# A graph layer with a mixture-of-experts block: a three-tile first chunk partly in plain fp32, a standing gate, and new places for splits and low sums

## What was changed

The first chunk gets three tiles, and a four-tile chunk stands later instead, so that only the first and the last have three. Only its pieces 0 to 7 are plain fp32; pieces 8 to 12 are split like all others, after all rows have been normalised, and the order of the statistics, deviations and row splits is new (`deviations_at`, `SPLIT_STEP`). VectorE's low sums of a chunk (`low_z`) come one piece later in its queue. In the gate product the 16 gate columns now are the weights and the rows move, so that the logits come out with the experts on partitions, and VectorE turns them by 32 x 32 squares. GpSimd starts on block 1's weights only when job 0 has ended. TensorE waits for a block's weights by bite: two of three ahead of the up product, the third ahead of the down product. In the one-tile job ahead of the last seven, the next job's input is prepared earlier and the three bites one step later, and the first gathered results are added only in the last two steps of job `HALF_2`. Declarations of buffers and semaphores are left out below.

```diff
@@ -25,7 +25,7 @@
 TILES = -(-N // P)
 NP = TILES * P
 WIDE = 4 * P
-FIRST = (0, 4, 8, 12, 16, 20, 23, 26)
+FIRST = (0, 3, 7, 11, 15, 19, 23, 26)
 CHUNKS = len(FIRST) - 1
 LAST = CHUNKS - 1
 
@@ -65,8 +65,9 @@
 ZERO_TO = 88
 SUB_AT = [30, 36, 42, 48, 54, 60, 66, 72, 78]
 
-WHOLE = tuple(range(PIECES))
-SPLIT_STEP = {u: u + 3 for u in WHOLE}
+WHOLE = tuple(range(8))
+SPLIT_STEP = {u: PIECES - 2 + max(u, 2 * u - 1) - max(0, u - 1) for u in WHOLE}
+AT_ONCE = 3
 WARM = 3
 TURN = 3
 GATHER = 8
@@ -87,7 +88,14 @@
 
 def rows_split_at(step):
 
-    return [u for u in range(PIECES) if SPLIT_STEP.get(u, u) == step]
+    return [u for u in reversed(range(PIECES)) if SPLIT_STEP.get(u, u) == step]
+
+
+def deviations_at(u):
+
+    if u < AT_ONCE:
+        return [u]
+    return [v for v in ((u, u + 1) if u == AT_ONCE else (u + 1,)) if v < PIECES]
 
 
 ROWS_SPLIT = [u for step in range(2 * PIECES) for u in rows_split_at(step)]
...
@@ -639,6 +650,8 @@
                         at, low_at = bite_at(bite)
                         split(into[:, at], into[:, low_at], raw_w[:, at], SUBS * n + bite + 1 - (SUB if n == BLOCKS - 1 else 0))
 
+
+            pool.wait_ge(s_chunk_down, HC)
             split_expert(1)
 
             pool.wait_ge(s_sorted_emptied, 16 * (ZERO_TO - ZERO_FROM))
@@ -765,13 +778,14 @@
 
             act.wait_ge(s_eps, 1)
             act.activation(small[:, 1:2], eps, ACT.Sqrt)
-            deviation(0)
             for u in range(PIECES):
+                for v in deviations_at(u):
+                    deviation(v)
                 norm(u)
-                if u + 1 < PIECES:
-                    deviation(u + 1)
+            for u in range(len(WHOLE), PIECES):
                 for v in rows_split_at(u):
                     high_xn(v)
+                high_adj(u)
             for q in range(1, CHUNKS):
                 for r in range(PIECES):
                     high_adj(q * PIECES + r)
@@ -812,10 +826,10 @@
                     at_least(act, s_chunk_down, k - 1)
                     at_least(act, s_chunk_product_low, k - 1)
                     act.activation(gT_h[b][:, 0:n * P], g[b][:, 0:n * P], ACT.Copy).then_inc(s_chunk_product_high, 1)
-                    if m == TURN and i + 1 < JOBS:
+                    if m == (0 if i == HALF_2 - 1 else TURN) and i + 1 < JOBS:
                         high_x(i + 1)
-                    if i == HALF_2 - 1 and 1 <= m <= SUB:
-                        high_bite(BLOCKS - 1, m - 1)
+                    if i == HALF_2 - 1 and 2 <= m < 2 + SUB:
+                        high_bite(BLOCKS - 1, m - 2)
                     if i == 0 and m == 2:
                         deviation2(LAST)
                         load_silu()
@@ -974,11 +988,15 @@
                 if m == 1:
 
                     dve.wait_ge(s_logit_parts, q + 1)
-                    pair = logit_bank(q)[:, 0:n * 2 * E].rearrange("p (t e) -> p t e", e=2 * E)
-                    dve.tensor_copy(e_last(logit_l[:, 0:n * E]), pair[:, :, E:]).then_inc(s_logit_low, 1)
-                    dve.wait_ge(s_logit_low, q + 1)
-                    dve.tensor_tensor(e_last(logit[:, 0:n * E]), pair[:, :, 0:E], e_last(logit_l[:, 0:n * E]),
-                                      ALU.add).then_inc(s_logit, 1)
+
+                    squares = logit_bank(q)[0:SQ, 0:n * P].rearrange("p (t k f) -> p k t f", t=n, k=P // SQ)
+                    for k in range(P // SQ):
+                        dve.transpose(logit_hl[k * SQ:(k + 1) * SQ, 0:n * SQ].rearrange("p (t f) -> p t f", t=n),
+                                      squares[:, k]).then_inc(s_logit_turned, 1)
+                    dve.wait_ge(s_logit_turned, P // SQ * (q + 1))
+                    parts = logit_hl[:, 0:n * SQ].rearrange("p (t f) -> p t f", t=n)
+                    dve.tensor_tensor(e_last(logit[:, 0:n * E]), parts[:, :, 0:E], parts[:, :, E:2 * E], ALU.add
+                                      ).then_inc(s_logit, 1)
                 if m == 2:
                     dve.wait_ge(s_logit, q + 1)
                     for j in range(n):
@@ -1008,16 +1026,15 @@
                         dve.tensor_tensor(tile8(before, t + j + 1), tile8(before, t + j), tile8(chosen, t + j),
                                           ALU.add).then_inc(s_before, 1)
 
-            stats(0)
-            mean_var(0)
-            inverse(0)
             for u in range(PIECES):
-                if u + 1 < PIECES:
-                    stats(u + 1)
-                    mean_var(u + 1)
-                    inverse(u + 1)
+                for v in deviations_at(u):
+                    stats(v)
+                    mean_var(v)
+                inverse(u)
+            for u in range(len(WHOLE), PIECES):
                 for v in rows_split_at(u):
                     low_xn(v)
+                low_adj(u)
             dve.wait_ge(s_consts_in, 16)
             dve.memset(tile8(before, 0), 0.0).then_inc(s_before, 1)
             for q in range(1, CHUNKS):
@@ -1026,7 +1043,7 @@
                     if q == 1:
                         for v in rows_split_at(PIECES + r):
                             low_xn(v)
-                    if r == 0:
+                    if r == 1:
                         low_z(q - 1)
                     if r == 3:
                         x1(q - 1)
@@ -1160,7 +1177,7 @@
 
                 q = i - HALF_2
                 count = 2 * tiles(i)
-                after = 2 if q == 0 else 0
+                after = HC - 2 if q == 0 else 0
                 done = [count * max(0, j - after) // (HC - after) for j in (m, m + 1)]
                 for n in range(*done):
                     add_y(2 * FIRST[q] + n)
@@ -1175,7 +1192,7 @@
                                       ).then_inc(s_chunk_product, 1)
                     if m == 0 and i not in (0, HALF_2):
                         chunk_y(i - 1)
-                    if m == TURN + 1 and i + 1 < JOBS:
+                    if m == TURN + 1 and i + 1 < JOBS and i != HALF_2 - 1:
                         low_x(i + 1)
                     if i == 1 and m == 0:
                         low_xT(LAST)
@@ -1226,8 +1243,11 @@
                         route_3()
                     if m == 5:
                         route_4()
-                if i == HALF_2 - 1 and 1 <= m <= SUB:
-                    low_bite(BLOCKS - 1, m - 1)
+                if i == HALF_2 - 1:
+                    if m == 1:
+                        low_x(i + 1)
+                    if 2 <= m < 2 + SUB:
+                        low_bite(BLOCKS - 1, m - 2)
                 if i >= HALF_2:
                     adds(i, m)
 
@@ -1345,14 +1365,12 @@
                 if q == 0:
                     pe.wait_ge(s_gate, 2)
                 pe.wait_ge(s_x1, 2 * q + 2)
-                for j in range(tiles_in(q)):
-                    at = logit_bank(q)[:, j * 2 * E:(j + 1) * 2 * E]
-                    for c in range(DC):
-                        start = zx_cols(q, c).start + j * P
-                        high, low = (x[:, start:start + P] for x in zx(q))
-                        hl = gate_hl[:, c * 2 * E:(c + 1) * 2 * E]
-                        pe.matmul(at, high, hl, start=(c == 0), stop=False, skip_group_check=True)
-                        mm = pe.matmul(at[:, 0:E], low, hl[:, 0:E], start=False, stop=(c == DC - 1), skip_group_check=True)
+                at = logit_bank(q)[0:2 * E, 0:tiles_in(q) * P]
+                for c in range(DC):
+                    high, low = (x[:, zx_cols(q, c)] for x in zx(q))
+                    hl = gate_hl[:, c * 2 * E:(c + 1) * 2 * E]
+                    pe.matmul(at, hl, high, start=(c == 0), stop=False, skip_group_check=True)
+                    mm = pe.matmul(at[0:E, :], hl[:, 0:E], low, start=False, stop=(c == DC - 1), skip_group_check=True)
                 mm.then_inc(s_logit_parts, 1)
 
 
@@ -1370,6 +1388,16 @@
                 if q and r == LOGITS_AT[q]:
                     logits(q - 1)
 
+            def weights_split(i, m, bites):
+
+                n = block_of(i)
+                if i != jobs_before(n):
+                    return
+                if i == HALF_2 and m == 0:
+                    pe.wait_ge(s_third_low, bites)
+                else:
+                    pe.wait_ge(s_weights_low, SUBS * n + SUB * (m // 2 - (i == HALF_2)) + bites)
+
             def chunk_up(i, m):
 
                 b, n, into = i % 2, tiles(i), half_of(block_of(i))
@@ -1377,13 +1405,8 @@
                 at_least(pe, s_chunk_product, i * HC + m - 1)
                 if i == 0 and m == 1:
                     pe.wait_ge(s_z_low, DC * CHUNKS)
-                if m % 2 == 0 and i == jobs_before(block_of(i)):
-                    if i < HALF_2:
-                        pe.wait_ge(s_weights_low, SUBS * block_of(i) + SUB * (m // 2 + 1))
-                    elif m == 0:
-                        pe.wait_ge(s_third_low, SUB)
-                    else:
-                        pe.wait_ge(s_weights_low, SUBS * block_of(i) + SUB * (m // 2))
+                if m % 2 == 0:
```

(9 more changed lines are left out.)

## What the kernel has to compute

```python
def _L0_gnn_ref(inp, adj, weight, bias):
    return jnp.matmul(adj, jnp.matmul(inp, weight)) + bias

def _L0_ffn_ref(x, gate_w, w1, w3, w2, sw1, sw3, sw2):
    ...
    logits = xf @ gate_w.T
    topk_w, topk_i = jax.lax.top_k(softmax(logits), 2)
    comb = jnp.zeros((t, 8)).at[jnp.arange(t)[:, None], topk_i].add(topk_w)
    for i in range(8):
        y = y + comb[:, i:i + 1] * _swiglu(xf, w1[i], w3[i], w2[i])
    return y + _swiglu(xf, sw1, sw3, sw2)

x = x + _L0_gnn_ref(_layernorm(x), adj, L0_gnn_weight, L0_gnn_bias)
x = x + _L0_ffn_ref(_layernorm(x), ...)
```

## Baseline

| what | value |
|---|---|
| median of 3 runs | 996.7 us (996.21 to 997.08) |
| the profiled execution | 996.98 us, span 995.2 us |
| granted TensorE clock | 1.00 |
| PE busy | 983.6 us, 99% of the span |
| DVE (VectorE) busy | 540.2 us, 54% |
| ACT (ScalarE) busy | 367.1 us, 37% |
| POOL (GpSimd) busy | 387.0 us, 39% |
| DMA | 131.38 MB, mean 132 GB/s |

### Its profile

How to read it: one execution, slowest core, us unless ns; L and a number is a source line. 1 busy time by engine, 2 the same in 40 slices (tenths; PEclk the granted TensorE clock), 3 DMA queues, 4 the chain that set the end, 5 groups by cost and what they waited for, 6 DMA issues and landing times.

```text
span 995.2 us, 14823 instructions
## 1 busy us (share of the span) xinstructions
PE 983.6 (99%) x5555; PEld 865.6 (87%) x5555; DVE 540.2 (54%) x1023; ACT 367.1 (37%) x595; POOL 387.0 (39%) x408
## 2 busy tenths in 40 slices
PE   9999999999999999999999999999999998999998
PEld 4488888889998888998989899998989897888898
DVE  5466675656646564444544554554545544555554
ACT  5534434344334343333333333333333342333332
POOL 0033243443453027735270826446170707523230
PEclk9999999999999999999999999999999999999999
DMA  9567778778733024442424345353423311322220
GB/s 354 155 209 241 238 213 259 248 223 248 228 143 111 1 69 144 140 99 59 117 80 91 121 129 172 94 174 80 107 81 74 112 38 40 100 63 64 64 65 33
DMA packets 109241, 131.38 MB, mean 132 GB/s; under 512 B 66320, under 2 KB 83984, under 8 KB 109168
## 3 DMA queue, kind: packets, MB, share of 16 engines
q1 hardware_dynamic: 98752, 99.60, 35.0%
q0 software_dynamic: 10416, 30.81, 8.7%
HBM read 92.11 MB, written 38.27 MB: 131 GB/s over the span
## 4 chain that ended last, share of the span: by engine, by line
PE 94%; DVE 3%; POOL 1%; ACT 1%; issue 1%; DMA 0%; POOLq 0%; DVEq 0%; ACTq 0%
PE bank L1394 44%; PE bank L1420 23%; PE bank L1304 18%; PE bank L1297 4%; PE bank L1323 2%; DVE adj_l L900 1%; DVE zx_l L909 1%; POOL W L613 1%; PE bank L1339 1%; PE bank L1355 1%; PE bank L1354 1%; PE bank L1362 0%; POOL W L611 0%; ACT zx_h L731 0%; DVE g L1174 0%
## 5 line engine op out<-in xcount | busy, mean ns | idle before, releaser
L1394 PE MATMUL bank<-xTc_h,W 128*128 128x512 f32 (+2 forms) x1488 | 457.2, 369 | 0.0
L1394 PEld LDWEIGHTS bank<-xTc_h,W 128*128 128x128 f32 x1488 | 276.4, 189 | 34.0
L1394 PE MATMUL bank<-xTc_l,W 128*128 128x512 f32 (+2 forms) x744 | 273.9, 368 | 0.0
L1174 DVE TENSOR_TENSOR g<-bank,sil 128x512 f32<-128x512 f32 (+2 forms) x186 | 116.4, 626 | 245.2 <-ACT sil L808 245.1
L1420 PE MATMUL bank<-W,gT_h 128*128 128x256 f32 x1302 | 243.2, 284 | 3.4 <-DVE gT_l L1187 3.4
L1420 PEld LDWEIGHTS bank<-W,gT_h 128*128 128x128 f32 x1302 | 210.9, 190 | 16.3 <-DVE gT_l L1187 7.5
L808 ACT ACTIVATE sil<-bank 128x512 f32<-128x512 f32 (+2 forms) x186 | 101.6, 546 | 324.9 <-PE bank L1394 324.9
L1304 PE MATMUL bank<-adj_h,xn_hl 128*128 128x512 f32 (+1 forms) x624 | 187.6, 375 | 3.2 <-DVE adj_l L900 3.2
L1420 PE MATMUL bank<-W,gT_l 128*128 128x256 f32 x651 | 183.9, 282 | 0.0
L1187 DVE TENSOR_TENSOR gT_l<-g,gT_h 128x512 fp32r<-128x512 f32 (+2 forms) x185 | 129.4, 700 | 82.0 <-ACT gT_h L814 82.0
L814 ACT ACTIVATE gT_h<-g 128x512 fp32r<-128x512 f32 (+2 forms) x185 | 107.6, 582 | 135.7 <-DVE g L1174 134.5
(11 more groups left out here) (118 smaller groups left out, 630.1 us busy)
## 6 DMA issues: line engine op xcount, KB each, us to landing
adj_raw<-adj_in SPq DMA_DIRECT2D x65, 512.0 KB, 4.3
raw_w<-experts_in SPq DMA_DIRECT2D x30, 768.0 KB, 4.4
adj_raw<-adj_in SPq DMA_DIRECT2D x26, 384.0 KB, 4.0
sorted_dram<-zrow POOLq DMA_DIRECT2D x54, 128.0 KB, 4.1
sorted_dram<-zrow POOLq DMA_DIRECT2D x20, 256.0 KB, 4.6
xt<-sorted_dram SPq DMA_DIRECT2D x64, 64.0 KB, 2.4
y_dram<-y_ring SPq DMA_DIRECT2D x8, 512.0 KB, 3.2
xt<-sorted_dram SPq DMA_DIRECT2D x64, 48.0 KB, 4.1
```

What stands on the lines that cost most here:

```text
L1174: dve.tensor_tensor(g[b][:, 0:n * P], bank[2 * b + 1][:, 0:n * P], sil[b][:, 0:n * P], ALU.mult).then_inc(s_chunk_product, 1)
L1394: mm = pe.matmul(dst[:, 0:n * P], w, moving, start=(k == 0), stop=(k == 3 * DC - 1))
```

## Measured

The kernel now needs 1.3% less time.

The changed kernel takes 983.83 us, median of 4 runs (983.47 to 984.19), against 996.58 us (996.21 to 997.08) before: a ratio of 0.9867 with a 95% interval of 0.9854 to 0.9881, 12.75 us less. The profiled execution took 984.13 us, with a span of 982.2 us.

A forecast was written before the change was run, and what follows sets the result against it. TensorE was taken to bound the kernel, so gains came from removing its work or waits for VectorE. Terms of 1.4 + 5 + 2.6 + 2.4 = 11.4 us gave 985.3 us, range 980 to 991.

The forecast's parts named there:

- First chunk: Start of the chunk stage: 4.9 us gained from columns, 3.5 us given back to squeezed normalisation, net about 1.4 us.
- Stalls in a shorter job 0: Strongest opposing case: normalisation at 3 us a pair plus VectorE stalls in job 0, ending at 1000 us; slower 0.04.
- Gate product: Logits: four wide products at 0.91 us replace sixteen narrow at 1.68 us per four tiles, saving 5 us.
- Low sums: Adjacency low half stops queueing behind the previous chunk's low sums: 2.6 us back of 3.2 us waited.
- Last block: Low product around the last block: 2.4 us back of 3.4 us waited, from later adds and waits by bite.
- Block 1's later split: Split moves off VectorE's busiest job, job 0, but stands before no TensorE wait: gains nothing.
- The 6.6 us of waits for VectorE: Over the whole kernel, TensorE was said to wait for VectorE only 6.6 us in all.

## Review

### Why the prediction came out right, with most of its terms off

The forecast was 985.3 us, between 980 and 991; measured were 983.83 us against 996.58 us. The direction and the sum held. The main cause of the gain is the chunk stage, in which TensorE multiplies the adjacency: it became 11.5 us shorter, 277.90 to 266.37 us. Putting one part back at a time makes that stage longer by 4.97 us (the old first chunk), by 4.64 us (the low sums' old place) and by 2.05 us (the old gate product): 11.7 us together, so these three carry the result, each by itself. That they add up so well is in part chance, as the stage varied by up to 1.4 us between runs with the same code in it. The later jobs give 1.8 us more in all.

- **First chunk: net 1.4 us forecast, from 4.9 us of saved columns less 3.5 us of waiting for the squeezed normalisation.** The columns were right. The waiting was mis-sized: TensorE waited 1.05 us for the first split piece in the changed kernel, and between nothing and 0.53 us in the four others with the same first chunk. The norms ran at 1.6 us a pair (the first starts at 5.25 us, the last ends at 26.21), the fast end of what had been estimated. What takes the gain back is something that the sum did not price: jobs 0 and 24 work on the first chunk's rows, so three tiles make them short as well. Stalls in a shorter job 0 were named as a danger, but only beside a slow normalisation and without a figure of their own. Against the old first chunk, jobs 0 to 22 are 1.33 us longer and the stretch from the one-tile job on 2.14 us, and the span is only 0.8 us shorter. With four tiles and eight plain pieces the kernel took 982.3 us, a ratio of 0.9847 to the kernel before, and jobs 0 and 24 lost nothing: the plain fp32 pieces replaced by split ones are the gain. By the stages of the traces the smaller chunk costs 3.4 us and brings 1.4, or 2.8 at most; the times of the two kernels lie too close to confirm it.
- **Gate product: 5 us forecast, 3.0 us measured.** The saving on TensorE is there, 1.68 us to 0.91 us for four tiles. Missing was VectorE's side: four transposes of 0.31 us and a sum, 2.1 us, stand where a copy and a sum of 0.19 us each stood, ahead of the next adjacency low half. TensorE waited 0.63 and 0.30 us for it in two chunks, which gained nothing; two others gained 0.5 to 0.6 us each.
- **Low sums: 2.6 us forecast, 3.9 us of span measured (4.6 us in the chunk stage, 4.1 of them from the second chunk on).** The mechanism was right. The waits were read as the whole price; a piece behind one also took 3.03 us instead of 2.73, so that a chunk with a wait of 0.42 us grew by 0.7 us.
- **Last block: 2.4 us forecast.** With the old order put back the stretch from the one-tile job to the last up product grows by 5.4 us. But only 1.3 us of that is won against the kernel before: with a four-tile job behind the one-tile job the old order costs 3.4 us (178.12 against 174.68), and the three-tile job makes it 5.4 us. There GpSimd's split and the first gathered rows have less time in which to end: TensorE waited 3.1 us at a stretch, and 3.4 us at half clock followed. Against a four-tile first chunk the changed kernel still loses 2.1 us there. Which part of the new order wins how much was not measured.
- **Block 1's later split: nothing forecast, 3.7 us of span measured, and 5.4 us in job 0 itself.** This step failed outright. "It stands before no TensorE wait" was read from the kernel before, where job 0 has four tiles and TensorE waited 0.2 us. With GpSimd's splits put back beside the three-tile job, VectorE's low products stretch from 0.56 to as much as 1.61 us, TensorE waits 3.0 us, and the granted clock falls to half behind that wait (0.59 over the next 4 us).

The five single undoings cost 3.0 + 3.9 + 0.8 + 4.7 + 3.7 = 16.1 us of span, more than the 13.0 us won: the later split and the new order at the last block partly make good what the three-tile chunk breaks. The forecast of 11.4 us of gain had its sum nearly right partly by luck: a waiting that was too large stood against losses and gains in the jobs that were left out or taken too small. The 6.6 us of waits for VectorE that it started from left out a third, of 1.5 us for an early memset, which the change does not touch.

The Trainium skill, in "SBUF — State Buffer", section "Who interferes with whom", says that VectorE and GpSimd share one pair of ports, that copies, casts and two-input instructions from SBUF can contend for it, and that the second to issue blocks until the first is done. The trace agrees: the cast of 128x4 took 1.25 us beside a GpSimd subtraction that ended 0.03 us before it, and 0.16 us alone. That GpSimd's work slows VectorE is shown by the run with its earlier start; that it does so by the ports is not tested apart from this.

### What to carry to other kernels

A tile or chunk size that several stages share must be priced in each of them: here a smaller first chunk shortened the stage it was meant for by about 1.4 us and cost 3.4 us in later stages whose jobs inherit its size, while the other half of the same idea, fewer plain fp32 pieces, worked with the old size as well. A short step leaves less time for work on other engines, so read what must end within the step (splits on GpSimd, first gathered rows, VectorE's extra duties) before it is shortened. And the idle time that a view of waits shows was here a lower bound of what a wait cost (0.7 us for 0.42 shown, 5.4 us for 3.8): look at the next piece's duration and the granted clock behind it.

### What the runs showed of the hardware

A wait of TensorE of 3.0 or 3.1 us was followed by windows with a granted clock of 0.59 and of 0.75 and 0.82, where the clock was half, 1.2 GHz, for part of the window; behind waits of 1.1 us and less it stayed at 1.00, and behind those of 1.5 and 1.7 us in the kernel before as well. GpSimd's two-input subtraction of 128x512 stretched even VectorE's smallest instructions, a 128x4 cast from 0.16 to 1.25 us. The gate product with 16 columns as weights and 512 moving took 0.23 us, whereas one with 128 columns of weights, loaded anew for each, and 8 or 16 moving took 0.11 us: half the price for a thirty-second or a sixty-fourth of the moving columns.
